# Joining the row maxima of two key segments for one head of four, with a ScalarE pass between them

## What was changed

In chunks 2 and 3, for head 0 of each group of four, the peaks of key segments 0 and 1 are handled as a pair. For segment 0 TensorE now makes the difference of the two segments' scores: a second matmul with negated queries (`qneg`) and the keys of segment 1 adds into the same slot. ScalarE writes the positive part of it to a tile `half` in SBUF. For segment 1 VectorE adds `half` to the scores and takes the maximum of that in the two-input operation. Since b + relu(a - b) is the larger of a and b, this is the maximum over both segments. VectorE makes `qneg` at the head of each of the two chunks, and fills the unused column of `pmax` once. The slots are released by `peak_copied` or `peak_read`, as the reader is ScalarE or VectorE.

```diff
@@ -962,6 +962,20 @@
 
 
 
+    COPIED_HEAD = 0
+
+    def turn_or(w):
+        return peaks[w][0] == "turn"
+
+
+    def half_of(w):
+        if turn_or(w) or len(peaks[w][2]) > 1:
+            return None
+        _, g, ((i, h, seg, _),) = peaks[w]
+        if cells[g][0] < 2 or h != COPIED_HEAD or seg > 1:
+            return None
+        return ("copied", "merged")[seg]
+
     BEFORE_TURN = 3
     peaks = []
     for g in range(NG):
...
+
+    copied = [half_of(w) == "copied" for w in range(len(peaks))]
+    merged = [half_of(w) == "merged" for w in range(len(peaks))]
+    COPIES = 2
+
+
+    def copies_upto(w):
+        return sum(copied[:w + 1])
+
+
+    def reads_upto(w):
+        return w + 1 - sum(copied[:w + 1])
+
+
+    def merges_of(k):
+        return [w for w in range(len(peaks)) if merged[w]][k]
 
     def column(n, h):
...
+        half = [sb(f"half{i}", [P, CH]) for i in range(COPIES)]
+        qneg = sb("qneg", [HROWS, NQ, CH], FP16)
...
@@ -1141,24 +1176,38 @@
 
             @block.tensor
             def _(pe):
+                def slot_free(w):
+                    if w < SLOTS:
+                        return
+                    if copied[w - SLOTS]:
+                        pe.wait_ge(peak_copied, START + copies_upto(w - SLOTS))
+                    else:
+                        pe.wait_ge(peak_read, START + reads_upto(w - SLOTS))
+
                 def peak(w):
                     _, g, unit = peaks[w]
                     c, n = cells[g]
                     if w == first_unit[g] and n == 0:
                         pe.wait_ge(q_loaded[c], 16 * LOADS)
                         pe.wait_ge(k_loaded[c], 16 * LOADS)
-                    pe.wait_ge(peak_read, START + w - SLOTS + 1)
+                    slot_free(w)
+                    if copied[w] and n == 0:
+                        pe.wait_ge(qneg_done, c - 1)
                     for i, h, seg, at in unit:
                         wd = width(g, i, seg)
                         last = nc.tensor.matmul(slot[w % SLOTS][:, at:at + wd],
                                                 qst[c % BUFS][rows_of(h), column(n, h), P * i:P * (i + 1)],
-                                                kst[seg][rows_of(h), column(n, h), 0:wd], start=True, stop=True)
+                                                kst[seg][rows_of(h), column(n, h), 0:wd], start=True,
+                                                stop=not copied[w])
+                        if copied[w]:
+                            last = nc.tensor.matmul(slot[w % SLOTS][:, :], qneg[:, n, P * i:P * (i + 1)],
+                                                    kst[1][rows_of(h), column(n, h), :], start=False, stop=True)
                     last.then_inc(peak_scored, 1)
 
                 def turn(w):
                     g = peaks[w][1]
                     dst = slot[w % SLOTS][:, :].bitcast(FP16)
-                    pe.wait_ge(peak_read, START + w - SLOTS + 1)
+                    slot_free(w)
                     pe.wait_ge(nmax_done, START + (g + 1) * NEGATE)
                     pe.sem_inc(gate, 1)
                     for i in range(HALVES):
...
@@ -1308,16 +1358,31 @@
                     nc.scalar.activation(as_pairs(kst[c][:, :, :]),
                                          first.fill_keys(c).to_broadcast([P, HP * CH // 2]), ACT.Copy
                                          ).then_inc(k_cleared[c], 1)
-                for b, (g, j) in enumerate(blocks):
-                    wd = CH - cut(cells[g][0], j)
-
-                    act.wait_ge(pv_done, START + b - PROBS + 1)
-                    for half in range(2):
-                        act.wait_ge(scored, START + 2 * b + half + 1)
-                        nc.scalar.activation(prob[(2 * b + half) % (2 * PROBS)][:, :, 0:wd], score[half][:, :, 0:wd],
-                                             ACT.Exp, scale=by).then_inc(exp_done, 1)
-                    if g and j == 0:
-                        copy_sums(g - 1)
+                def exponentials(b, half):
+                    wd = CH - cut(cells[blocks[b][0]][0], blocks[b][1])
+                    if half == 0:
+                        act.wait_ge(pv_done, START + b - PROBS + 1)
+                    act.wait_ge(scored, START + 2 * b + half + 1)
+                    nc.scalar.activation(prob[(2 * b + half) % (2 * PROBS)][:, :, 0:wd], score[half][:, :, 0:wd],
+                                         ACT.Exp, scale=by).then_inc(exp_done, 1)
+
+
+                def copy_half(w):
+                    k = copies_upto(w) - 1
+                    if k >= COPIES:
+                        act.wait_ge(peak_read, START + reads_upto(merges_of(k - COPIES)))
+                    act.wait_ge(peak_scored, START + w + 1)
+                    nc.scalar.activation(half[k % COPIES][:, :], slot[w % SLOTS][:, :], ACT.Relu
+                                         ).then_inc(peak_copied, 1)
+
+                for kind, which, part in steps:
+                    if kind == "scores":
+                        exponentials(which, part)
+                        g, j = blocks[which]
+                        if g and j == 0 and part == 1:
+                            copy_sums(g - 1)
+                    elif kind == "peak" and copied[which]:
+                        copy_half(which)
                 copy_sums(NG - 1)
 
             @block.vector
@@ -1332,7 +1397,13 @@
                         wd = width(g, i, seg)
                         column_of = TPC * (PAIR * (h % SHARE) + h // SHARE) + i
                         src, dst = slot[w % SLOTS][:, at:at + wd], pmax[g % 2][:, column_of, seg:seg + 1]
-                        if seg == cells[g][0]:
+                        if merged[w]:
+                            k = sum(merged[:w])
+                            dve.wait_ge(peak_copied, START + k + 1)
+                            last = nc.vector.tensor_tensor_reduce(out=sums[w % SLOTS][:, at:at + wd], in0=src,
+                                                                  in1=half[k % COPIES][:, :], scale=1.0, scalar=LOWEST,
+                                                                  op0=ALU.add, op1=ALU.max, accum_out=dst)
+                        elif seg == cells[g][0]:
                             dve.sem_inc(gate, 1)
                             last = nc.vector.tensor_tensor_reduce(out=sums[w % SLOTS][:, at:at + wd], in0=src,
                                                                   in1=mask_qk[:, CH - wd:CH],
@@ -1343,8 +1414,21 @@
                     last.then_inc(peak_read, 1)
 
 
+                def negate_queries(c):
+                    dve.wait_ge(q_loaded[c], 16 * LOADS)
+                    rows = qst[c % BUFS][rows_of(COPIED_HEAD), :, :].rearrange("p (n a) t -> p n a t", a=PAIR)
+                    nc.vector.tensor_scalar(qneg[:, :, :], rows[:, :, 0, :], -1.0, None, ALU.mult).then_inc(qneg_done, 1)
+                    if c == 2:
+                        dve.wait_ge(nmax_done, START + NQ * c * NEGATE)
+                        for i in range(2):
+                            nc.vector.memset(pmax[i][:, TPC * COPIED_HEAD:TPC * (COPIED_HEAD + 1), 0], LOWEST
+                                             ).then_inc(lowest_done, 1)
+
+
                 def negate(g):
-                    dve.wait_ge(peak_read, START + last_unit[g] + 1)
+                    dve.wait_ge(peak_read, START + reads_upto(last_unit[g]))
+                    if cells[g] == (2, 0):
+                        dve.wait_ge(lowest_done, 2)
                     if g:
                         dve.wait_ge(peak_scored, START + turn_of[g - 1] + 1)
                     nc.vector.tensor_reduce(nmax[:, :], pmax[g % 2][:, :, 0:cells[g][0] + 1], AX.X, ALU.max,
@@ -1396,6 +1480,11 @@
 
                 nc.vector.memset(acc[:, :], 0.0).then_inc(acc_cleared, 1)
                 for w in range(len(peaks)):
+                    g = peaks[w][1]
+                    if w == first_unit[g] and cells[g][0] >= 2 and cells[g][1] == 0:
+                        negate_queries(cells[g][0])
+                    if copied[w]:
+                        continue
                     if peaks[w][0] == "turn":
                         keep_rows(w)
                     else:
```

More of the change, by code:

```diff
@@ L105 @@
     STEPS = (
-        "peak_scored", "peak_read", "nmax_done", "scored", "exp_done", "pv_done", "acc_copied", "early_turned",
+        "peak_scored", "peak_read", "peak_copied", "nmax_done", "scored", "exp_done", "pv_done", "acc_copied", "early_turned",
         "early_den_done", "early_y_done", "early_e_done", "early_added", "early_kept", "early_summed")
@@ L1055, in attention_stage @@
         earlier = [EarlierInputs(nc, ctx, scr, b) for b in range(EARLIER_BUFS)]
+        half = [sb(f"half{i}", [P, CH]) for i in range(COPIES)]
+        qneg = sb("qneg", [HROWS, NQ, CH], FP16)
+        qneg_done = sem("qneg_done")
+        lowest_done = sem("lowest_done")
         early_den = [sb(f"early_den{i}", [P, H]) for i in range(2)]
@@ L1074, in attention_stage @@
```

(6 more changed lines are left out.)

## The program it belongs to

```python
xn = layernorm(x)                                  # x: 4 x 2048 x 256, 16 heads of 16
q, k = split(xn @ W_attn); v = heads(xn)
scores = where(causal, q @ k.T / sqrt(16), -1e9)   # per head, 2048 x 2048
attn = softmax(scores); y = attn @ v               # row maximum, exponential, product
e = v[1:] - y[:-1]
y2 = tril(qa @ ka.T) @ e                           # qa from q, ka from xn @ W_k2
out = x + merge(y) @ W_proj + merge(y2) @ W_proj + ffn(xn)
```

## Where the time went without the edit

| what | value |
|---|---|
| median of 3 executions | 570.07 us (569.53 to 570.76) |
| the profiled execution, its time | 569.67 us |
| its span on the slowest core | 568.0 us (all cores 563.3 to 568.0) |
| TensorE busy | 499.3 us, 88% |
| VectorE busy | 453.5 us, 80% |
| ScalarE busy | 331.3 us, 58% |
| peak reductions, line 1342 | 384, 239.4 us |
| peak reductions with the mask, line 1337 | 256, 111.0 us, and 21.0 us of accumulator reads |

### Profiler output for the unedited kernel

The page is one execution under the profiler, slowest core; times in us unless marked ns, Lnnn a source line. Parts: engine busy times, 40 slices in busy tenths (PEclk is TensorE's granted clock), DMA queues, the critical chain, the costliest instruction groups (busy, mean ns, idle before and its releaser), DMA issues. The chain is left out here.

```text
span 568.0 us, 11075 instructions; the slowest of 8 cores (563.3 to 568.0 us)
## 1 busy us (share of the span) xinstructions
PE 499.3 (88%) x4124; PEld 199.3 (35%) x4124; DVE 453.5 (80%) x1194; ACT 331.3 (58%) x420; POOL 50.6 (9%) x106
## 2 busy tenths in 40 slices
PE   0969997897899999999999999999998998787995
PEld 0545765232323222322222222222223223326774
DVE  3387274986899999999999999999999982517773
ACT  1165533564457676686777677687787878580111
POOL 1720000200010100030000000000000001202220
PEclk9979999577889999999999999999999999998999
DMA  7228841062003400001513000000000003402001
GB/s 202 94 87 209 187 149 37 1 94 59 20 20 58 76 20 20 2 18 32 82 48 104 2 1 1 2 1 3 2 1 2 1 0 96 148 2 76 10 21 48
DMA packets 29160, 28.91 MB, mean 51 GB/s; under 512 B 3505, under 2 KB 28338, under 8 KB 29106
## 3 DMA queue, kind: packets, MB, share of 16 engines
q1 hardware_dynamic: 26626, 24.26, 18.0%
q10 hardware_dynamic: 1840, 1.84, 1.1%
q0 software_dynamic: 640, 2.10, 1.0%
HBM read 16.52 MB, written 11.54 MB: 49 GB/s over the span
## 5 line engine op out<-in xcount | busy, mean ns | idle before, releaser
L1317 ACT ACTIVATE prob<-score 128x1024 f32<-128x1024 f32 (+3 forms) x320 | 271.7, 897 | 124.3 <-PE score L1188 69.2
L1342 DVE TENSOR_REDUCE pmax<-slot 128x1 f32<-128x512 f32 x384 | 239.4, 682 | 7.7 <-PE slot L1153 7.4
L1153 PE MATMUL slot<-kst,qst 64*128 64x512 f16 (+3 forms) x640 | 188.7, 368 | 25.3 <-DVE pmax L1337 7.2
L1181 PE MATMUL score<-qst,kst 64*128 64x512 f16 (+3 forms) x640 | 151.5, 356 | 2.5 <-ACT prob L1317 2.1
L1204 PE MATMUL acc<-prob,val 128*17 128x512 f32 (+3 forms) x1280 | 151.9, 547 | 0.2 <-ACT yraw L1298 0.2
L1153 PEld LDWEIGHTS slot<-kst,qst 64*128 64x128 f16 x640 | 50.4, 95 | 207.3 <-DVE pmax L1342 126.0
L1337 DVE CUSTOM_DVE_ANT_0 sums<-slot,mask_qk 128x256 bf16<-128x256 f32 (+3 forms) x256 | 111.0, 485 | 5.3 <-PE slot L1153 2.8
L1181 PEld LDWEIGHTS score<-qst,kst 64*128 64x128 f16 x640 | 38.2, 95 | 22.9 <-ACT prob L1317 11.5
L1188 PE MATMUL score<-mask_kq,pick 64*128 64x64 f16 x512 | 44.5, 196 | 0.0
L1188 PEld LDWEIGHTS score<-mask_kq,pick 64*128 64x128 f16 x512 | 34.8, 99 | 11.4 <-issue 1.6
L1204 PEld LDWEIGHTS acc<-prob,val 128*17 128x17 f32 x1280 | 21.6, 96 | 36.5 <-issue 31.7
(11 more groups left out here) (158 smaller groups left out, 367.3 us busy)
## 6 DMA issues: line engine op xcount, KB each, us to landing
kst<-k_scratch SPq DMA_DIRECT2D x24, 128.0 KB, 4.4
qst<-q_scratch SPq DMA_DIRECT2D x24, 128.0 KB, 6.3
x_all<-x_in SPq DMA_DIRECT2D x4, 512.0 KB, 10.6
xn_scratch<-xn SPq DMA_DIRECT2D x4, 512.0 KB, 6.3
q_scratch<-part SPq DMA_DIRECT2D x8, 256.0 KB, 3.9
k_scratch<-part SPq DMA_DIRECT2D x8, 256.0 KB, 3.2
y_scratch<-yt POOLq DMA_DIRECT2D x8, 256.0 KB, 2.3
earlier_yraw<-y_scratch SPq DMA_DIRECT2D x4, 512.0 KB, 4.3
```

The lines of the kernel that those rows point to most:

```text
L1153: last = nc.tensor.matmul(slot[w % SLOTS][:, at:at + wd], qst[c % BUFS][rows_of(h), column(n, h), P * i:P * (i + 1)], kst[seg][rows_of(h), ...
L1181: last = nc.tensor.matmul(score[half][:, e, 0:wd], keys, qst[c % BUFS][rows_of(h), column(n, h), t0:CH], start=True, stop=not diag)
L1317: nc.scalar.activation(prob[(2 * b + half) % (2 * PROBS)][:, :, 0:wd], score[half][:, :, 0:wd], ACT.Exp, scale=by).then_inc(exp_done, 1)
L1342: last = nc.vector.tensor_reduce(dst, src, AX.X, ALU.max)
```

## Timing with the edit

The edit hardly moved the run time (+0.43%).

| | before | after |
|---|---|---|
| median of 20 executions each, beside each other | 570.85 us | 573.68 us |
| ratio | | 1.0043 (95% interval 1.0027 to 1.0060) |
| the profiled execution, its time and span | 569.67, 568.0 us | 571.56, 569.8 us |
| TensorE / VectorE / ScalarE busy | 499.3 / 453.5 / 331.3 us | 498.4 / 438.5 / 345.7 us |

The kernel is slower by 0.43%: 2.8 us between the medians, about 2.5 us by the ratio. VectorE has 15.0 us less to do, and the time goes up.

A forecast was written before the change was run, and what follows sets the result against it. VectorE was taken to set the pace in the last two chunks: 21.8 us removed, less 2.7 us returned and 5 us for negation, leaves 14.1; less 4.8 us of handovers, about 9.3 us gain: 560.8 us, between 554 and 571.

The forecast's parts named there:

- A microsecond taken from VectorE is worth nearly one: Last two query chunks: VectorE sets the pace, so its saving, 14.1 us net, shows almost fully in the time.
- mostly fit: 32 more TensorE matmuls in chunks 2 and 3, 12 us at most, mostly fit into the time its loads wait.
- The handover to ScalarE: Chunks 2 and 3: each of 32 ScalarE copies stands behind an exponential; charged 0.15 us each, 4.8 us.
- The forecast way to a slower kernel: Slots seldom all full, two reads cover each handover: 0.86 us x 32 = 27.5 us stalls, 583.5 us; slower 0.11.
- Negation and refill: Chunk heads: VectorE negates queries in two passes, the first peak waits; 2.5 us each with refill, 5 us together.

## Review

### Why the prediction was wrong

The prediction was 560.8 us, a gain of 9.3 us; the kernel takes 573.68 us against 570.85 before. The gain is missing because VectorE's saving was worth about half of itself, and the added matmuls and ScalarE passes cost all of that half. That alone would leave the kernel level. The main cause that it is slower at all is the placing of one small operation. VectorE negates the queries of a chunk at the moment in which TensorE wants to open that chunk. The two chunks consist of four cells each, one for every group of four heads; the first of each opens the chunk, and the other six don't. A cell's time is that from one reduction of the finished maxima to the next. In the trace TensorE stands still for 2.66 and 2.63 us at the two openings, and the opening cells take 3.1 and 1.3 us longer on the core shown (the second one 2.6 on most cores). On the cores where the granted clock fell after the stop, that fall makes up 1.3 to 1.4 us of an opening. With the negation moved five peaks ahead and all else kept, both cells were 5.8 us shorter together, the two cells that took the negation in grew by 0.4 and 0.5 us, and the kernel took 567.18 us, a ratio of 0.9925 (0.9889 to 0.9960) to before.

Point by point:

- **"A microsecond taken from VectorE is worth nearly one."** This is the step that failed. The six cells that open no chunk lose 24 reductions, whose starts lie 0.60 us apart where they follow each other, 14.4 us in all. With nothing else added (neither matmuls nor ScalarE pass, and the negation moved) they became only 7.6 us shorter, 194.2 to 186.6 us: about half. The reading behind it was that TensorE's weight loads wait 86.3 us for VectorE from 250 to 450 us. A weight load can wait while the matmuls ahead of it still run, and the longest of these waits, up to 0.9 us, lie under products with the values that last 1.05 us. The row for the loads tells when the next slot came free, not that TensorE had nothing to do. From 250 to 450 us the matmuls of the same line waited only 3.0 us for the same reductions. A product and the load that waits under it, and the row of the matmuls, core 1 before:

```profile
203.98 1.05 PE L1204 MATMUL acc<-prob,val 128*17 128x512 f32 x8
...
204.96 0.09 PEld L1153 LDWEIGHTS slot<-kst,qst 64*128 64x128 f16 x1 [0.85 <-DVE pmax L1342]
```

```profile
PE slot L1153 <- DVE pmax L1342: 3.0, 14, 0.3
```

- **The 32 added matmuls "mostly fit".** They got no price and have a small one. In the six cells they cost 2.2 us without the ScalarE pass (186.6 to 188.8), 3.1 us with it (191.3 to 194.4), and 2.2 us when matmuls were doubled in the kernel before (194.2 to 196.4). At 0.22 us from start to start, 24 of them are 5.3 us. So four to six tenths of their time was hidden: "mostly" says too much, and a term of 3 to 4 us for all 32 was left out of the sum.
- **The handover to ScalarE, 0.15 us each, 4.8 us.** The size was somewhat short: the pass cost the six cells 4.6 us without the matmuls (186.6 to 191.3) and 5.5 us with them (188.8 to 194.4). That is 0.19 to 0.23 us for each of the 24. The way it costs was half right. VectorE was to stand still for a copy that comes late; with the negation moved it waited for copies only 2.3 us from 250 to 450 us, but 8.5 us for slots to be filled, 1.6 us before the change. No run takes away the pass and keeps the slot held, so what each of the two costs is not shown. The forecast way to a slower kernel, 0.86 us for each, did not happen.
- **Negation and refill, 5 us.** The number fits (4.4 us longer opening cells on core 1, 5.7 in the median of the cores), but by luck: the operation takes 0.68 us and not up to 3, and the rest is TensorE and ScalarE standing still, and on most cores the clock that fell after it. As the term was in the sum at 5 us, it is not what made the prediction wrong, though it is what makes the kernel slower. What the prediction left out is that this term could be avoided by placing, while the others could not.

Put together for the six cells: 7.6 us from VectorE's saving, 7.7 us given back to matmuls and pass (186.6 to 194.4), nothing left. The charge at the chunk heads then has nothing to stand against it. On core 1 the eight cells grew by 4.6 us together (259.2 to 263.8 us). What follows them was 1.6 us shorter (101.9 to 100.3 us) and what comes ahead of them 1.1 us (206.9 to 205.8 us); why is not settled. For the same reason the 0.75% by which the kernel with the negation moved is faster than before is not the worth of the change: in the stage it is ahead of before by 0.3 us on core 1.

In the windows of the kernel before, TensorE's matmuls filled 47.77 us of 50 and VectorE 49.38. That is no proof that TensorE was full: with 32 matmuls doubled in the kernel before, the six cells grew by 2.2 us where the matmuls take 5.3, and the time was 570.27 us, ratio 0.9990 (0.9958 to 1.0022). The Trainium skill, page "Perfetto Trace Analysis", section "Identifying the Most-Contended Engine", warns that the busy share of matmuls is a poor measure of how near TensorE is to its limit, because matmuls are pipelined. The run with the doubled matmuls agrees: they went in at less than half their own time. What holds the six cells when matmuls and pass are both left out is not settled. No engine is busy for more than about 97% of the time there from 350 to 450 us; a coupling of the engines through three slots and two score buffers would do it, but that is only argued, and no run changed their number.

### What to carry to other kernels

Where two engines are busy for some 95% of the time, count on a part of what is taken from the busier one, and price each small wait that is added to the second and third engine against that part, not against the whole. An operation that prepares data for another engine belongs to where its inputs have landed and its reader is still some steps away: here two operations of 0.68 us cost 5.8 us at the chunks' heads, one of them cost 6.6 us where its input had not landed, and each 0.4 to 0.5 us in between. A wait of the weight loads is not a wait of TensorE; read the idle time of the matmuls beside it (86.3 us against 3.0 here).

### What the runs showed of the hardware

TensorE's granted clock fell after a stop of 2.6 to 2.7 us in 12 of 16 cases (two openings on eight cores), up to 1.5 us after TensorE had begun again. With the negation moved there was no such stop, and the granted clock stayed at 1.00 in all eight cells of all cores. Windows of the kernel after on core 0, behind the same wait at the head of chunk 3:

```profile
318.00:321.00 3.00, 3.00 (x18) 0.53 (x18) 1.78 (x5) 2.05 (x2) 0.00 (x0) 0.59 0.03 7
321.00:324.00 3.00, 2.86 (x29) 0.85 (x26) 2.84 (x5) 1.96 (x3) 0.00 (x0) 1.00 0.01 1
```

The granted clock was 0.59 over 3 us, mostly the lower level of 1.2 GHz (the upper one is 2.4 GHz), though TensorE was busy throughout, and then 1.00 again. Core 1 was granted 1.00 from 315 to 325 us in the same execution. Its cell took 39.2 us, that of core 0 and of four others 40.5 us. At the head of chunk 2 core 1 was granted 0.83 from 205 to 215 us and took 30.2 us, and core 4 was granted 1.00 and took 28.8. So the dip costs 1.3 to 1.4 us on top of the wait. The Trainium skill, page "TensorE: Matmul & The Clock Gate", section "Part 1: The HAM clock gate (the "warmup" mystery)", has two levels, of which the lower is the default and activity releases the higher. The trace agrees: the level falls after the stop and comes back while the array works.

Successive reductions of 128x512 from PSUM overlap a little: 683 ns is the duration of one, but five in a row took 3.07 us in the timeline after, 0.60 us from start to start:

```profile
270.58 3.07 DVE L1413 TENSOR_REDUCE pmax<-slot 128x1 f32<-128x512 f32 x5
```

The fp16 negation of 64x2048 between tiles in SBUF took 0.68 us, where 746 ns for an fp32 operation of 512 columns from PSUM had suggested up to 3 us.
